# An LSTM with a state-space block behind it: sums of u ahead of the convolution, the last pieces and their output tiles laid out anew

**Profile.** The page is one execution under the profiler, slowest core; times in us unless marked ns, Lnnn a source line. Parts: engine busy times, 40 slices in busy tenths (PEclk is TensorE's granted clock), DMA queues, the critical chain, the costliest instruction groups (busy, mean ns, idle before and its releaser), DMA issues.

```text
span 1893.7 us, 124428 instructions
## 1 busy us (share of the span) xinstructions
PE 1815.2 (96%) x52834; PEld 1414.6 (75%) x52834; DVE 1388.0 (73%) x7266; ACT 1121.6 (59%) x4565; POOL 337.7 (18%) x1544
## 2 busy tenths in 40 slices
PE   6988999999999999999999999999999999999997
PEld 3666777777777777777777777777777777788875
DVE  8787667777676777767777676777767777777776
ACT  5655565565655656566565555656566565656554
POOL 1111111111111111111111111111111111111111
PEclk9999999999999999999999999999999999999999
DMA  6111111111111211111111111111112111211110
GB/s 236 54 47 35 49 54 38 54 54 44 54 52 40 63 44 55 44 47 55 49 54 48 49 53 45 57 41 54 55 40 63 50 57 39 60 38 56 44 35 25
DMA packets 112292, 100.75 MB, mean 53 GB/s; under 512 B 20225, under 2 KB 86069, under 8 KB 110710
## 3 DMA queue, kind: packets, MB, share of 16 engines
q1 hardware_dynamic: 111448, 90.70, 15.8%
q10 hardware_dynamic: 288, 2.10, 0.3%
HBM read 50.77 MB, written 41.94 MB: 49 GB/s over the span
## 4 chain that ended last, share of the span: by engine, by line
PE 77%; DVE 9%; ACT 9%; issue 2%; POOL 2%; DMA 1%; SPq 0%; DVEq 0%; ACTq 0%
PE recA L561 28%; PE recB L568 18%; PE pw L520 14%; PE pbc L645 13%; ACT act L846 4%; DVE tr L969 4%; ACT recA L772 3%; DVE pre L978 2%; POOL h L487 2%; DVE hz L1004 1%; PE pu L618 1%; PE pw L504 1%; PE po L665 1%; ACT tc L861 1%; PE po L658 1%
## 5 line engine op out<-in xcount | busy, mean ns | idle before, releaser
L846 ACT ACTIVATE act<-pre 128x64 f32<-128x64 f32 (+1 forms) x1024 | 255.8, 250 | 714.8 <-DVE pre L978 708.2
L568 PE MATMUL recB<-whi,hz 128*32 128x128 f16 x16352 | 576.5, 219 | 0.0
L568 PE MATMUL recB<-wlo,hz 128*32 128x128 f16 x16352 | 576.5, 219 | 0.0
L561 PE MATMUL recA<-whi,hz 128*16 128x256 f16 x8176 | 515.1, 274 | 52.8 <-DVE hz L1004 45.0
L561 PE MATMUL recA<-wlo,hz 128*16 128x256 f16 x8176 | 512.0, 273 | 0.0
L568 PEld LDWEIGHTS recB<-whi,hz 128*32 128x32 f16 x16352 | 437.4, 97 | 9.5
L568 PEld LDWEIGHTS recB<-wlo,hz 128*32 128x32 f16 x16352 | 437.4, 97 | 2.2
L561 PEld LDWEIGHTS recA<-whi,hz 128*16 128x16 f16 x8176 | 199.9, 88 | 278.5 <-DVE hz L1004 259.3
L969 DVE STREAM_TRANSPOSE tr<-recA 128x256 f32<-128x256 f32 x512 | 229.9, 449 | 237.9 <-PE recA L561 236.8
L645 PE MATMUL pbc<-yt,wpk 128*128 128x256 f32 (+1 forms) x1216 | 332.8, 381 | 0.0
L487 POOL TENSOR_TENSOR h<-osc,tc 128x16 f32<-128x16 f32 x1024 | 226.7, 221 | 450.0 <-ACT tc L861 450.0
(11 more groups left out here) (162 smaller groups left out, 2122.1 us busy)
## 6 DMA issues: line engine op xcount, KB each, us to landing
xw_rows<-xs SPq DMA_DIRECT2D x128, 256.0 KB, 2.3
seed<-xw_rows SPq DMA_DIRECT2D x1008, 32.0 KB, 2.0
xn<-in_x_dram SPq DMA_DIRECT2D x32, 256.0 KB
out_dram<-ot SPq DMA_DIRECT2D x32, 256.0 KB, 3.2
seed<-in_L_cond_Wh_dram ACTq DMA_DIRECT2D x2, 1024.0 KB, 6.5
wpk<-in_L_cond_Wh_dram SPq DMA_DIRECT2D x2, 1024.0 KB, 12.2
wlo<-in_L_cond_Wx_dram SPq DMA_DIRECT2D x2, 1024.0 KB, 13.6
xs<-in_L_cond_Wx_dram SPq DMA_DIRECT2D x1, 1024.0 KB, 10.0
```

Source lines behind the costliest of these rows:

```text
L561: ins = pe.matmul(rec[0][32 * j:32 * j + 2 * NB, 0:256].rearrange("p (c f) -> p c f", c=2), h[:, 2 * NB:4 * NB], w[:, k, :, :].rearrange(" ...
L568: ins = pe.matmul(rec[1][32 * j:32 * j + 32, 0:128], h[:, 2 * NB * (1 - c):2 * NB * (1 - c) + 32], w[:, k, 4 * (2 + c) + j, :], start=Fals ...
L846: act_eng.activation(act[q][:, q:G, :].rearrange("p g n -> p (g n)"), pre[q][:, q:G, :, :].rearrange("p g c b -> p (g c b)"), ACT.Tanh, sc ...
```

**Old kernel.**

| | before |
|---|---|
| median of 3 runs | 1898.25 us (1895.62 to 1898.38) |
| profiled execution, its own time | 1895.59 us |
| its span | 1893.7 us |
| PE busy | 1815.2 us (96%) |
| DVE, ACT, POOL busy | 1388.0, 1121.6, 337.7 us |
| chain that ended last | PE 77%, DVE 9%, ACT 9% |
| granted TensorE clock, mean | 0.997 |

**Reference program.**

```python
# LSTM: a = x_t @ Wx + b + h @ Wh;  i, f, o = sigmoid(...), g = tanh(...)
c = f * c + i * g;  h = o * tanh(c)
y = x + hs
# second part, N = 64 states, K = 8 taps, conv_w = cond
conv = conv_b + sum(y_pad[:, k:k+L] * conv_w[k] for k in range(K))
proj = conv @ Wp + bp
B, C = softplus(proj[..., :N]), tanh(proj[..., N:])
u = y @ Ws + bs
state = decay * state + dt * B_t * u_t          # step by step
out = y + (C * states) @ Wo + bo
```

**Patch.** The sums of u are issued ahead of the step's convolution jobs instead of behind them, in every step but the last (T). The convolution of the pieces LAST-1 (13), LAST (14), LAST+1 (15) and of the last piece gets other steps; the later work of piece 13 begins one step earlier and its tanh of C is no longer put off. The two output tiles of blocks 13 and 14 take two steps each (residual and first half of the matmul together, then second half and store), and stand in other steps; block 10's tiles follow the rule of the blocks before it. A half-size convolution job counts 0.26 instead of 0.23 in `pe_load`.

```diff
-        NEAR_END = {LAST - 2: ([(0, 18, 3, 2), (18, 32, 12, 1)], 20, 26, 0.65),
-                    LAST - 1: ([(0, 64, -3, 3)], 12, 18, 0.65),
-                    LAST: ([(0, 32, -9, 3), (32, 59, 2, 3), (59, 64, 11, 5)], 8, 12, 0.9),
-                    LAST + 1: ([(0, 32, -1, 5)], 2, 5, 0.8)}
+        NEAR_END = {LAST - 2: ([(0, 20, 4, 2), (20, 32, 14, 1)], 20, 26, 0.65),
+                    LAST - 1: ([(0, 33, -3, 3), (33, 49, 8, 4), (49, 64, 12, 3)], 12, 17, 0.65),
+                    LAST: ([(0, 10, -12, 2), (10, 64, -7, 3)], 8, 12, 0.9),
+                    LAST + 1: ([(0, 4, -1, 4), (4, 32, 0, 5)], 2, 5, 0.8)}
...
-                conv_when[i] = [(0, 5, T - 4, 5), (5, 11, T - 3, 6), (11, 18, T - 2, 7), (18, 28, T - 1, 10),
+                conv_when[i] = [(0, 18, T - 4, 6), (18, 28, T - 1, 10),
                                 (28, jobs, T, KC)]
...
-            if i == LAST - 1:
-
-                act_at = dict(ACT_AT, c=4)
...
-            if n < NBLK - 6:
+            if n < NBLK - 5:
                 slot = base + 60
             elif i not in NEAR_END:
                 slot += 3
-            elif i == LAST - 1:
-                slot = base + 43
-            elif i == LAST:
-                slot -= 1
+            elif i >= LAST - 1:
+
+                slot = max(slot, base + 43) if i < LAST else slot
+                for z in range(2):
+                    if TT * z < e and e - a == TB:
+                        out_when[n, z] = (slot + 1 + 2 * z, slot + 1 + 2 * z, slot + 2 + 2 * z)
+                if e - a < TB:
+                    out_when[n, 0] = (T - 5, T + 1, T + 1)
+                continue
             for z in range(2):
-                if TT * z < e and a < TT * z + TT and (a <= TT * z):
-
-                    slot = min(slot + 3, T - 1)
-                    while evacuates(slot):
-                        slot += 1
-                    out_when[n, z] = (slot - 2, slot - 1, slot) if e - a == TB else (T - 4, T + 1, T + 1)
+
+                slot += 3
+                while evacuates(slot):
+                    slot += 1
+                out_when[n, z] = (slot - 2, slot - 1, slot)
...
-                    pe_load[first + (j - lo) // rate] += 0.46 * NB * (conv_order(i)[j][3] - conv_order(i)[j][2]) / COLS
+                    pe_load[first + (j - lo) // rate] += 0.46 if NB * (conv_order(i)[j][3] - conv_order(i)[j][2]) == COLS else 0.26
...
             def beside(t):
                 for i in range(NP):
+                    for k in range(KC):
+                        if u_when[i][k] == t < T:
+                            y_u(i, k)
                     for lo, hi, first, rate in conv_when[i]:
                         for j in due(t, first, rate, hi - lo):
                             conv(i, lo + j)
                     for k in range(KC):
-                        if u_when[i][k] == t:
+
+                        if u_when[i][k] == t == T:
                             y_u(i, k)
```

**Outcome.** The edit hardly moved the run time (-0.43%).

The changed kernel took 1887.42 us (median of 5 runs, 1886.47 to 1890.71); the kernel before, measured beside it, 1896.35 us (5 runs, 1894.67 to 1898.38). The ratio is 0.9957, 95% interval 0.9944 to 0.9970: faster, by some 8 to 9 us. The profiled execution took 1889.26 us, its span 1887.5 us.

The account below looks back on a forecast made before the run. Each step was taken as bound by the wait for the gates (3.53 us) or, when overfilled, by TensorE's work (3.77 with u). 1898.25 - 6 (order of u) - 1 (layout) gave about 1891; forecast 1891.0 us, range 1886.0 to 1897.5.

Parts of the forecast that it names:

- The mechanism: Steps with u on TensorE: u directly behind the recurrence, whose weights are narrow too, saves one width change, 0.17 us each.
- the main term: Steps with u, 64 before the last step, some two thirds probably TensorE-bound: 40 x 0.15 is 6 us off.
- its 0.17 us for a change of width: From the convolution's 128-column weights to u's 64: u follows after 0.63 us, one full matmul is worth 0.46.
- room for the gain: A step with u takes 3.77 us, 0.24 over one that waits for the gates alone; that excess can hold the gain.
- The 1 us for the new layout of the last pieces: Last pieces: moved convolutions and output tiles end in steps that are partly full themselves, so only 1 us off.
- The prediction's bound: Last 51 steps: 185.34 us against 51 x 3.53 = 180.0, so 5.3 us is all there is for the layout.
- u would pay a full step in width on both sides: u between recurrence and convolution pays 0.17 us twice instead of once: 40 x 0.17 more, less 1 us, 1904; chance of slower 0.07.
- the gap would merely move: The gap at u in TensorE's steps only changes place: 1897 us; chance of a result within 0.2% 0.23.

**Why the prediction was right.**

**The main cause of the outcome** is the order of u alone. With u moved ahead of the convolution and nothing else changed the kernel took 1888.67 us against 1897.31, ratio 0.9953 (0.9936 to 0.9970); the whole change gave 0.9957. In the trace of the changed kernel the 64 steps with u took 8.46 us less.

**The mechanism held.** The prediction read, from a gap of 0.63 us between the convolution's matmul and u, that going from weights of 128 columns to u's 64 costs TensorE time, and that u beside the recurrence, whose weights are narrow too, makes one such step in width fewer. The waits of TensorE's weight loads mark the places (line waited for, total us, times, longest). In the kernel before:

```profile
PEld pu L618 <- issue: 17.3, 52, 0.3
...
PEld pw L520 <- issue: 5.5, 32, 0.2
```

In the changed kernel:

```profile
PEld pbc L646 <- issue: 10.1, 59, 0.2
```

u's weight load stood idle 0.33 us each time (17.3 over 52) with no semaphore to wait for, and the projection's behind it 0.17 us. Now u's load shows no such wait, and the convolution's behind u 0.17 us (10.1 over 59). The idle time of a load marks a change of width but is not its price: with u as the last work of its step u's load stands idle 0.33 us again (19.5 over 59), and that kernel is as fast as with u first. What both orders have in common is that one side of u is the recurrence.

Two runs speak for the step in width and against the place in the queue. With u as the last work of its step, against the recurrence on the other side, the kernel took 1887.3 us, as little as with u first. With u left where it was but summed with weights of 128 columns it took 1891.27 us, ratio 0.9968, although each half of the array then streams twice the columns. The second run also halves the number of u's matmuls; the first does not, and gains more.

The Trainium skill says so in general terms: "Changing tiling mode (not just tile) drains the TensorE" (TensorEngine Tiling (Array Packing), Key Properties). This case's traces agree: in the same place u starts 0.63 us behind the convolution with weights of 64 columns and 0.54 us with 128; the section gives no price, and the prices here are this case's own. The Trainium skill also says that the profiler estimates the ends of TensorE's instructions (Perfetto Trace Analysis, Tensor Engine Instruction (MATMUL, LD_WEIGHTS)). The traces fit that: the convolution's group is listed as 0.70 us long while its neighbour can start after 0.35, so all prices here are taken from starts.

**The size of the main term was a little low.** The prediction took 40 steps at 0.15 us, 6 us. It was 44 steps at 0.19 (8.3 of the 8.46 us). The prediction had taken its 0.17 us for a change of width as 0.63 less 0.46, with 0.46 for an undisturbed convolution from three half-size matmuls ahead of a projection. A single gap does not hold the price, since it depends on what comes next. In the kernel before, a full-size convolution is followed after 0.54 us by an output matmul with weights of 128 columns (the first two lines below). Where a projection follows, it starts after 0.35 us, but its own successor only 0.43 us later (with u last in its step: 1513.22, 1513.57, 1513.99).

```profile
1508.56 0.70 PE L645 MATMUL pbc<-yt,wpk 128*128 128x256 f32 x2
1509.10 0.60 PE L665 MATMUL po<-woa,ys 65*128 65x256 f32 x2
...
1516.84 0.50 PE L520 MATMUL pw<-wxh,xl 128*128 128x512 f32 x1
1517.18 0.40 PE L520 MATMUL pw<-wxl,xh 128*128 128x512 f32 x1
```

The whole stretch holds it. From the convolution's start to the second projection's it is 0.77 us without u between, 1.34 with u in its old place (1515.84 to 1517.18, the last line) and 1.21 there with u in 128 columns: u cost the step 0.57 us, wide 0.44. First or last in the step it costs 0.37. The change is worth 0.57 less 0.37, 0.20 us; that the 0.17 from the one gap came near it is partly luck, for that gap shrank by 0.28 and 0.09 came back between the first and the second projection (0.34 up to 0.43). That the 3.77 us step had room for the gain, 0.24 us over the 3.53 of a step that waits for the gates alone, was right: it went to 3.57.

**The 1 us for the new layout of the last pieces was not shown.** With the layout alone the kernel took 1896.22 us against 1897.31, ratio 0.9997 (0.9988 to 1.0007). Its trace has 0.46 us less in the last 19 steps and 1.14 us less in steps 384 to 415, but 1.06 us more between: the convolution jobs moved forward filled steps that had room before. One step, 423, even helps it by 0.66 us, and the stall of 0.49 us that TensorE had in that step before is not shown to be the old layout's. With u first in both, the traces with the new and the old layout differ by 0.6 us from step 384 on, 0.4 of it in step 423. The prediction's bound, that the last 51 steps held 5.3 us over the floor in all, was the reason to give it little.

**The rivals.** That u would pay a full step in width on both sides (slower, 1904) did not happen: u starts 0.16 us behind the recurrence's last matmul, which is what the convolution paid there before. So going from the recurrence's narrow weights to u's 64 columns cost no more than going to 128; that it costs nothing is not shown. That the gap would merely move (1897) was true in part only: a wait of 0.17 us stands between u and the convolution now, but the one of 0.17 behind u has gone with the one of 0.33 ahead of it.

The predicted fall of 7.25 us from 1898.25 is a ratio of 0.9962; measured was 0.9957. The sum came out this near because its two terms were off in opposite directions: some 2 us too little for the order of u, 1 us for a layout of which no gain is shown.

**What to carry to other kernels.**

On TensorE, look at the starts on either side of each change of weight width: order the small operations of a step so that narrow ones stand next to narrow ones, at the edge of the full-width work and not in its middle. Price a change from a stretch that begins and ends with the same two operations, not from one gap. The gain is read from one step and multiplied by the steps that this engine bounds, here 44 of 64; steps with room give nothing. Levelling the last pieces by hand moved work from full steps into others that were full afterwards, and the sum stayed where it was.

**What the hardware showed unexpectedly.**

A sum with weights of 128 columns was cheaper than one with 64 in the same place, although both halves of the array streamed all 256 columns instead of 128 each: 0.13 us a step. The wide form with twice the streaming cost the step 0.44 us, the narrow one with full-width work on both sides 0.57, and the narrow one beside the recurrence 0.37.

Single steps of one execution stretched without any change near them: step 1 of the changed kernel by 1.59 us (a DMA's data came late), steps 296 and 297 by 0.79 us together; step 423 of the kernel before held a stall of 0.49 us. One profiled pair differs by such steps, here 6.2 us in span (1893.7 to 1887.5) where the steps with u differ by 8.46.
